# Pair products of a recommender tower: duos chosen by ScalarE's modelled clock, VectorE's row sums held and made in groups

## The edit

The constant BACKLOG of ScalarE goes from 2.5 to 5.0 and that of GpSimd from 1.5 to 3.0. Where both an item and a duo can be placed, the duo is no longer taken in proportion to what is left of each, but when the model's ScalarE clock, with all unassigned units added to it, is less than 2 us ahead of the model's VectorE clock, or when at most eight items are left. A unit that goes to VectorE is put in a list, and its step is placed behind the next group of TensorE's sums, before a duo that would otherwise come too close in the ring of rows, or after the last duo of a half.

```diff
--- before.py
+++ after.py
@@ -46,7 +46,8 @@
 TRANSPOSES = 0.4
 EVACUATE = 0.38
 REDUCE = {"act": 1.95, "pool": 2.8, "dve": 0.6}
-BACKLOG = {"act": 2.5, "pool": 1.5}
+BACKLOG = {"act": 5.0, "pool": 3.0}
+SOON = 2.0
 DENSE_EVERY = 5
 
 
@@ -154,11 +155,11 @@
 
 
 
-    steps, who = [], []
+    steps, who, held = [], [], []
     now = {"pe": 0.0, "dve": 0.0, "act": 0.0, "pool": GATHERS_END}
     freed, made, unit_made = [0.0] * (SLOTS + 1), [], []
     taken = items = duos = summed = cleared = placed = 0
-    turn, rows_z = 0.0, False
+    rows_z = False
     dense = [("rows_z", 0)] + [("dense_1", 0, n) for n in range(N1 // P)]
     dense += [("dense_2", 0, n) for n in range(N2 // P)] + [("dense_3", 0)]
 
@@ -185,6 +186,7 @@
         steps.append(("sum", summed, count))
         run("pe", made[summed + count - 1], SWITCH + SUM * count)
         summed += count
+        release(len(who))
         if summed == ENTRIES * (h + 1):
             steps.append(("copy_z", h))
 
@@ -199,7 +201,15 @@
                     break
         run(engine, ready, REDUCE[engine])
         who.append(engine)
-        steps.append(("reduce", u))
+        if engine == "dve":
+            held.append(u)
+        else:
+            steps.append(("reduce", u))
+
+    def release(before):
+
+        while held and held[0] < before:
+            steps.append(("reduce", held.pop(0)))
 
     def work(step, times):
         done = run("pe", freed[1 - SLOTS], BLOCKS)
@@ -220,16 +230,17 @@
         can_item = items < 2 * len(ITEMS) and taken > MS * (items // 32) + ITEMS[items % 32][1]
         can_duo = duos < 2 * len(DUOS) and taken > MS * (duos // 32) + 2 * DUOS[duos % 32][0] + 1
         if can_item and can_duo:
-            left_items, left_duos = 2 * len(ITEMS) - items, 2 * len(DUOS) - duos
-            turn += left_duos / (left_duos + max(left_items - LAST_ITEMS, 0))
-            take_duo = turn >= 1
-            turn -= take_duo
+
+            behind = (2 * duos - len(who)) * REDUCE["act"]
+            take_duo = 2 * len(ITEMS) - items <= LAST_ITEMS or now["act"] + behind < now["dve"] + SOON
         elif can_item or can_duo:
             take_duo = can_duo
         else:
             take_fields()
             continue
         if take_duo:
+
+            release(2 * duos + 4 - ROW_RING)
             work(("duo", *divmod(duos, 32)), unit_made)
             duos += 1
         else:
@@ -242,10 +253,12 @@
         due.append(2 * duos)
         while len(who) < due[max(0, placed - REDUCE_LAG)]:
             reduce_next()
-        if dense and len(who) >= UNITS + 4 and summed >= ENTRIES and placed % DENSE_EVERY == 0:
+        if 2 * duos in (UNITS, 2 * UNITS):
+            release(len(who))
+        if dense and len(who) - len(held) >= UNITS + 4 and summed >= ENTRIES and placed % DENSE_EVERY == 0:
             steps.append(dense.pop(0))
             run("pe", 0.0, 4 * BLOCKS / 2)
-        if len(who) == 2 * UNITS and not rows_z and items >= 2 * len(ITEMS) - 2:
+        if len(who) == 2 * UNITS and not held and not rows_z and items >= 2 * len(ITEMS) - 2:
             steps += dense + [("rows_z", 1)]
             rows_z = True
     assert rows_z
```

## The program it belongs to

```python
e = jnp.stack([tbl_0[ids[:, 0]], ..., tbl_31[ids[:, 31]]], axis=1)   # 512 x 32 x 64
p, q = e[:, ids_x, :], e[:, ids_y, :]                                # the 496 pairs i < j
pw = jnp.einsum('bpi,pij->bpj', p, w)                                # w: 496 x 64 x 64
z = jnp.einsum('bpj,bpj->bp', pw, q)
h = jnp.concatenate([z, dense_ctx], axis=1)
h = jnp.maximum(h @ W_top1 + b_top1, 0.0)
h = jnp.maximum(h @ W_top2 + b_top2, 0.0)
y = h @ W_top3
```

## Baseline

| what | value |
|---|---|
| time, median of three runs | 242.57 us (242.3 to 243.43) |
| the profiled execution: its time, its span | 243.54 us, 241.6 us |
| TensorE matmul, busy | 205.8 us (85%) |
| VectorE, busy | 181.9 us (75%) |
| ScalarE, busy | 158.9 us (66%) |
| GpSimd, busy | 143.1 us (59%), 120.9 us of it gathers |
| VectorE's sums of units (L604) | 45 |
| mean granted TensorE clock | 0.985 |

### Profiler output for the unedited kernel

The page is one execution under the profiler, slowest core; times in us unless marked ns, Lnnn a source line. Parts: engine busy times, 40 slices in busy tenths (PEclk is TensorE's granted clock), DMA queues, the critical chain, the costliest instruction groups (busy, mean ns, idle before and its releaser), DMA issues.

```text
span 241.6 us, 5389 instructions
## 1 busy us (share of the span) xinstructions
PE 205.8 (85%) x1504; PEld 134.2 (56%) x1504; DVE 181.9 (75%) x234; ACT 158.9 (66%) x1217; POOL 143.1 (59%) x193
## 2 busy tenths in 40 slices
PE   0009859699799998989889899999999999999986
PEld 0006535456566556455655547757578675747563
DVE  6002464459899999999999998989969979999210
ACT  0022010109797999999999987979979989980021
POOL 4777777777777777777777777770514637510000
PEclk9999997889999999999999999999999999999999
DMA  3999999994313311111111111110000000000000
GB/s 70 179 177 211 206 183 200 205 160 138 68 34 79 72 34 29 27 24 29 29 29 30 27 29 24 30 27 10 0 3 0 3 3 3 1 3 0 0 3 0
DMA packets 40922, 14.36 MB, mean 59 GB/s; under 512 B 37820, under 2 KB 38332, under 8 KB 40893
## 3 DMA queue, kind: packets, MB, share of 16 engines
q1 hardware_dynamic: 33916, 9.51, 21.8%
q0 software_dynamic: 4096, 4.20, 9.2%
q10 hardware_dynamic: 2880, 0.30, 1.1%
HBM read 14.00 MB, written 0.00 MB: 58 GB/s over the span
## 4 chain that ended last, share of the span: by engine, by line
PE 54%; DVE 13%; POOL 12%; issue 11%; ACT 5%; DMA 3%; DVEq 0%
PE slots L720 15%; PE slots L659 15%; POOL gathered L453 12%; PE z_ps L748 11%; DVE rows L591 5%; ACT rows L507 5%; PE slots L772 3%; PE slots L787 3%; PE slots L778 3%; PE slots L680 3%; DVE products L568 2%; DVE products L574 2%; DVE row_sums L604 2%; DMA gathered<-in_tbl,ids_sb 2%; DMA ids_sb<-in_ids 1%
## 5 line engine op out<-in xcount | busy, mean ns | idle before, releaser
L453 POOL DMA_INDIRECT gathered<-in_tbl,ids_sb x128 | 120.9, 945 | 40.1 <-issue 36.6
L507 ACT ACTIVATE rows<-rows 128x64 f32<-128x64 f32 x584 | 139.7, 243 | 4.0 <-DVE rows L591 3.8
L507 ACT ACTIVATION_READ_ACCUMULATOR rows<-rows 128x1 f32 x584 | 110.6, 189 | 0.0
L659 PE MATMUL slots<-e_pairs,weights 64*128 64x256 f32 x448 | 67.8, 422 | 5.7 <-DVE products L574 2.3
L720 PE MATMUL slots<-weights,e_pairs 64*128 64x256 f32 x512 | 68.7, 391 | 4.1 <-DVE rows L591 2.7
L591 DVE TENSOR_TENSOR rows<-slots,gathered 128x1024 f32<-128x1024 f32 x52 | 62.4, 1215 | 2.4 <-PE slots L720 1.9
L568 DVE TENSOR_TENSOR products<-slots,e_pairs 128x1024 f32<-128x1024 f32 x43 | 51.9, 1217 | 14.4 <-PE slots L659 14.4
L720 PEld LDWEIGHTS slots<-weights,e_pairs 64*128 64x128 f32 x512 | 48.8, 189 | 17.4 <-issue 14.1
L659 PEld LDWEIGHTS slots<-e_pairs,weights 64*128 64x128 f32 x448 | 43.1, 198 | 25.6 <-issue 22.4
L574 DVE TENSOR_TENSOR products<-slots,e_pairs 128x512 f32<-128x512 f32 x42 | 26.9, 683 | 26.2 <-PE slots L659 26.0
L468 POOL TENSOR_TENSOR rows<-rows 128x256 f32<-128x256 f32 (+4 forms) x50 | 19.8, 396 | 26.9 <-DVE rows L591 23.3
(11 more groups left out here) (39 smaller groups left out, 73.0 us busy)
## 6 DMA issues: line engine op xcount, KB each, us to landing
weights<-in_L_rec_w SPq DMA_DIRECT2D x48, 128.0 KB
gathered<-in_tbl,ids_sb POOLq DMA_INDIRECT x128, 2.5
weights<-in_L_rec_w SPq DMA_DIRECT2D x10, 64.0 KB
weights<-in_L_rec_w SPq DMA_DIRECT2D x6, 96.0 KB
w_sb<-in_W_top SPq DMA_DIRECT2D x1, 512.0 KB
w_sb<-in_W_top SPq DMA_DIRECT2D x32, 2.0 KB
w_sb<-in_W_top SPq DMA_DIRECT2D x24, 4.0 KB
weights<-in_L_rec_w SPq DMA_DIRECT2D x10, 32.0 KB, 2.3
```

Of the source, the lines that this page charges most:

```text
L453: pool.indirect_dma_start(out=gathered[:, t, x % GATHER_RING, f, :], out_offset=None, in_=tables[2 * m + f], in_offset=bass.IndirectOffset ...
L507: last = nc.scalar.activation(of, of, ACT.Copy, accum_out=row_sums_of(u)[:, t, k:k + 1])
L659: return nc.tensor.matmul(slot(s, odd)[:, HALF * c:HALF * c + HALF], weights_of.rearrange("k p l -> k (p l)"), fields, start=True, stop=True)
```

## Expected

TensorE and VectorE were taken to bound the kernel in turn. From 242.6 us, 4.4 us won early and 2 us lost to late duos gave about 240; forecast 240.0 us, range 235.0 to 245.5.

## On the chip

The kernel now needs 4.7% more time.

The changed kernel takes 254.52 us (median of four runs, 252.88 to 254.69) against 242.6 us before: a ratio of 1.0468, 95% interval 1.0424 to 1.0512. It is slower by 12 us.

What follows compares the result with a forecast made beforehand.

Steps and rivals of the forecast that it cites:

- The early gain: From 60 to 140 us, half of TensorE's estimated 8.8 us of idle time is won, 4.4 us.
- VectorE makes six or eight sums of units fewer: Longer backlogs send units to ScalarE and GpSimd; six or eight fewer for VectorE, about 4.7 us of its time.
- The duos put off cost 2 us: Near the end, some 24 duos in a row open 15 us of gaps, perhaps 13 filled; 2 us counted lost.
- The filling: Near the end, dense layers and transposes of both halves fill perhaps 13 of the 15 us of gaps.
- the count: Near the end, some 24 put-off duos come in a row, by a count of the order.
- the price of 0.64 us: Gap per duo near the end: VectorE, helped by ScalarE and GpSimd, needs about 1.7 us, TensorE 1.06.
- The way in which the forecast would fail: Items run out much earlier, 35 duos follow each other, 22 us of gaps open, 13 filled; time near 247 us.
- The sign of the forecast: Whole kernel: faster by over 0.5% chance 0.61, within 0.5% 0.16, slower by over 0.5% 0.23.
- The longer backlogs only relieve VectorE: Longer backlogs send more units to ScalarE and GpSimd, sparing VectorE about 4.7 us; no loss from them was counted.

## Afterwards

### Why the prediction was wrong

The forecast was 240.0 us, faster by 1%; the kernel takes 254.5 us. The main cause is the choice between items and duos: it puts duos off, and when they are made up for, VectorE and ScalarE can't sum their rows at TensorE's pace, and ScalarE's copies, which TensorE needs, come late behind its sums. It costs some 7 to 8 us: with that choice alone the kernel took 250.2 us against 242.8, with it put back 246.6 against 254.5. With most of VectorE's and ScalarE's sums of rows left out in the second half, where 31 duos follow each other, it took 247.2. The second cause, about 4 us, is the longer backlogs, by subtraction (246.6 us with them and the held sums, 242.2 with the held sums alone); a kernel with the backlogs alone wasn't run.

*The early gain* (half of TensorE's 8.8 us of idle time, 4.4 us). This held up to 100 us. TensorE was busy 19.93 of 20 us from 80 to 100 us, before 17.80, and 5.4 us of matmul work ahead at 100 us (3.6 to 5.5 us in the four kernels with this order up to there). But the estimate counted on 60 to 140 us, and at 140 us 0.6 us was left.

*VectorE makes six or eight sums of units fewer.* It made seven fewer, 38 for 45 at 0.675 us. But units are no use as a total: VectorE was busy 4.4 us less in all, and idle for half of the stretch from 100 to 120 us, where the stall left it without work, then busy for 38.2 of the 40 us from 180 to 220 us.

*The duos put off cost 2 us.* This is the step that failed most: the loss measured between 180 and 230 us was 8.2 us. The step took 24 duos in a row at a gap of 0.64 us each, 15 us, with 13 of them filled by dense layers and transposes. The order has 31 in a row, and 31 times 0.64 is 20 us. The filling can be read off the kernel with the sums cut, whose TensorE waits for nothing there: 30 of the duos and all between them took 39.9 us, of which the other work was 10.9 us, not 13, and a duo 0.97 us, not 1.06 (the chain of the kernel before has duos at 1.06 and at 0.86 us). The changed kernel took 46.5 us for the same work, 6.6 us more. 20 less 10.9 is 9 us, near the 8.2 us measured, so the count was the term most in error and the filling the next; that the price of 0.64 us comes out about right is partly luck, as it took VectorE to bound the run and most of TensorE's late waits were for ScalarE's copies. The way in which the forecast would fail was named, 35 duos in a row, 9 us lost and 247 us. That is what happened late in the kernel, and it leaves out the 7.0 us lost from 100 to 120 us and the 4.5 us from 140 to 180 us. The sign of the forecast hung on two counts of an order that a short function fixes.

*The longer backlogs only relieve VectorE.* This was left out of the sum altogether. ScalarE also copies each transposed field pair to e_pairs, which TensorE and VectorE need before the next item, and the outputs of the dense layers, and it does its work in order. In the kernel before it was already busy 19.2 of 20 us from 80 to 100 and from 180 to 200 us. With more sums allowed to pile up, the copies came late: all engines' waits for those of the fields rose from 1.0 to 14.2 us, TensorE's own for any copy of ScalarE from 0.6 to 13.1 us, and one of them left TensorE idle for 5.23 us at 102 us, after which it had lost 7.0 us against the kernel before in 20 us, more than the whole early gain. TensorE's waits were 6.4 us with the long backlogs and the old choice, 3.8 with the new choice and the short backlogs, and 1.2 with the held sums alone. With the copies of fields moved ahead of up to two units of sums all waits for them were 2.5 us, against 14.2, and TensorE was 6.5 us ahead at 140 us in place of 0.6. The time of that kernel, 251.8 us (248.9 to 253.3), says only that this is worth up to a few us: TensorE then waited 7.1 us for the copies to z_sb and h_sb, which still stood behind sums.

*The clock.* The granted clock was 0.91 over 100 to 120 us, the stretch with the 5.23 us of idle time, and again over 120 to 140, where the kernel before had 1.00 from 60 us on. A share of 0.91 means that a part of the stretch ran at 1.2 GHz and not at 2.4. The Trainium skill's page "TensorE: Matmul & The Clock Gate", section "What's actually happening", says that a gate lowers the clock when TensorE has been less busy; the trace agrees. A stall costs somewhat more than its own length by it.

*GpSimd's late gathers* are a visible wait that cost little. The last eight gathers waited 14.8 us for the last duo of the first half, as that duo was put off too, and ended at 177 us in place of 163. But TensorE waited for gathered fields 3.7 us in the whole kernel, before 5.3, and with the sums cut the late loss vanished although its gathers waited just as long (14.1 us).

*The held sums* cost nothing: 242.2 us alone, 0.9953 of the kernel before (0.9915 to 0.9992).

### What to carry to other kernels

Where cheap and dear pieces share a pipeline, taking the cheap ones first borrows time: the gain early shows up at once on the engine that was waiting, and the dear ones come back as a block that the secondary engines can't keep up with. Count how many of the dear kind fall into each stretch of the order, not the totals; the longest run alone doesn't tell either, as an order with no more than four duos in a row took 257.3 us. An engine that both feeds the critical path and does work that can wait needs a short queue of the latter, or all of its feeds placed ahead of it: with one kind of copy moved, the other kinds were waited for.

### What the runs showed of the hardware

Sums of rows went at the pace of before whether made one by one or in groups: 675 ns on VectorE, in both kernels, and 1.91 us a unit on ScalarE (7.64 us for four units in both chains). A record's length is not that pace. From 184 to 208 us, with ScalarE saturated, its two records of a sum last 262 and 208 ns in the changed kernel, before 241 and 188, and the sums still start 0.239 us apart. With ScalarE busy 20.00 us of 20, VectorE full and GpSimd busy 16.01 us from 200 to 220 us, none of them slowed another's pace that a row would show; why ScalarE's records are longer there isn't shown.
